# Gated cross-attention and causal layer: a longer prologue, x loaded batch by batch, FFN weights transposed in four parts

### What is the reference?

```python
def reference(x, ctx, mask, g_xattn, g_ffn, Wq, bq, Wk, bk, Wv, bv, W_gate, W_qkv):
    # x (16, 128, 256), ctx (16, 128, 256), mask (16, 1, 256)
    # cross attention over the 256 columns, 16 heads of 8 rows
    xn = layernorm(x)
    q, k, v = Wq @ xn + bq, Wk @ ctx + bk, Wv @ ctx + bv
    m = mask[:, :, :, None] * mask[:, :, None, :]
    dot = m * (q.T @ k) / sqrt(8) - (1 - m) * 1e6           # per head, 256 x 256
    x = x + tanh(g_xattn) * ((softmax(dot) * m) @ v)
    # causal attention over the 128 rows, 16 query heads of 16, one k and v chosen by the gate
    xn = layernorm(x)
    gating = softmax(xn @ W_gate.T)                          # (16, 128, 16)
    q, k, v = split(xn @ W_qkv.T)
    k, v = the head of k and v with the largest gating, v times that gating
    return x + tanh(g_ffn) * (causal_softmax(q @ k.T / 4) @ v)
```

### What was edited?

The pipeline starts one step earlier (-4), and each step takes one batch. Batches enter one head earlier within a step. x is loaded a batch at a time, one batch ahead of ctx, where before 12 batches came in one transfer; its moments are taken two steps before it enters. The weights of the causal layer are loaded in step 1 and transposed in four parts, one at head 10 of each of the steps 4 to 7, in a bank that the output transposes share. The stack of batch s+3 is read in step s, behind the exp scores of batch s-1, where before that of s+2 was read. In head 15 the value copy stands ahead of the exp. The last level of batch 0 is computed ahead of its values, and ScalarE issues half of its level writes. The values have six buffers for five, and their fills, with that of `one_rows`, are spread over the prologue, with a part on VectorE.

```diff
--- before
+++ after
-V_RING = 5
+V_RING = 6
...
         def schedule(cross_step, causal_step):
-            for s in range(-3, B + 2):
+            for s in range(-4, B + 2):
                 cross_step(Batch(s))
...
         def entering(s):
-            if s.c == -1:
-                return [(Batch(2), -6), (Batch(3), 0)]
-            b = s + (3 if s.c < -1 else 4)
-            return [(b, 0)] if live(b) else []
+            return [s + 4] if live(s + 4) else []
...
         def moments_due(s):
 
-            if s.c >= 0:
-                return [s + 4] if live(s + 4) else []
-            return {-3: [Batch(0), Batch(1)], -2: [Batch(2)], -1: [Batch(3)]}.get(s.c, [])
+            if s.c == -4:
+                return [Batch(1), Batch(2)]
+            return [s + 6] if live(s + 6) else []
+
+        FFN_WEIGHTS = 4
+
+        def ffn_weights_due(s):
+
+            return s.c - FFN_WEIGHTS if 0 <= s.c - FFN_WEIGHTS < 4 else None
 
...
+        def write_k_levels(eng, b):
+            for pair, level, n in K_RUNS:
+                eng.dma_start(pairs[b.index][1, pair:pair + n].rearrange("n d r h c -> (d r h) n c"),
+                              qk_levels[:, b.slot(), 1, level:level + 1, :].to_broadcast([P, n, C]))\
+                    .then_inc(levels_out[b.slot()], DMA)
...
+            def load_x(b):
+                sp.dma_start(xs[:, b, :], x[b]).then_inc(x_loaded[b % (2 * RING)], DMA)
+
+            load_x(0)
...
                 sp.dma_start(ctx[:, b.slot(RING), :], ctx_in[b.index]).then_inc(in_loaded[b.slot(RING)], DMA)
                 sp.dma_start(mask_all[:, b.slot(RING), :], mask[b.index].to_broadcast([P, C]))\
                     .then_inc(in_loaded[b.slot(RING)], DMA)
+                if b.c + 1 < B:
+                    load_x(b.c + 1)
 
             def write_levels(b):
...
                 sp.wait_ge(S["qk_low"], b.times(1, 1))
                 for pair, level, n in Q_RUNS:
                     sp.dma_start(pairs[b.index][0, pair:pair + n].rearrange("n d r h c -> (d r h) n c"),
                                  qk_levels[:, b.slot(), 0, level:level + n, :]).then_inc(levels_out[b.slot()], DMA)
-                for pair, level, n in K_RUNS:
-                    sp.dma_start(pairs[b.index][1, pair:pair + n].rearrange("n d r h c -> (d r h) n c"),
-                                 qk_levels[:, b.slot(), 1, level:level + 1, :].to_broadcast([P, n, C]))\
-                        .then_inc(levels_out[b.slot()], DMA)
+                if b.c > 0:
+                    write_k_levels(sp, b)
...
             def load_stack(b):
                 if not live(b):
                     return
 
+                reached(sp, S["scores_exp"], b, H, H - RING * H)
                 sp.wait_ge(levels_out[b.slot()], b.uses(LEVEL_DMAS * DMA, LEVEL_DMAS * DMA))
                 if b.c == 0:
                     sp.wait_ge(S["aug_written"], 2 * LEVELS * DMA)
...
             def cross_step(s):
-                load_max(s)
-                if s.c < 0:
+                if s.c < -1:
+                    load_inputs(s + 6)
+                    write_levels(s + 4)
+                    load_stack(s + 4)
+                if s.c >= 0:
+                    load_max(s)
                     write_levels(s + 3)
+                if s.c >= -1:
+                    load_inputs(s + 6)
+                if s.c >= 0:
                     load_stack(s + 3)
-                elif s.c > 0:
-                    load_stack(s + 2)
-                if s.c >= 0:
-                    write_levels(s + 3)
-                load_inputs(s + 5)
-                if s.c == -2:
-                    load_x(4, B, S["x_rest"])
-                if s.c == -1:
+                if s.c == 1:
                     sp.dma_start(wqkv_rows[:, :, :], W_qkv.rearrange("(n p) c -> p n c", p=P)).then_inc(S["qkv_in"], DMA)
                     sp.dma_start(wgate_rows[:, :], W_gate).then_inc(S["qkv_in"], DMA)
...
-            nc.gpsimd.memset(one_rows[:, :], 1.0).then_inc(S["fill_ready"], 1)
...
             def cross_step(s):
-                for b in moments_due(s):
-                    inverse_std(rstd[:, b.slot(), :], S["norm_stats"], S["rstd_ready"], b)
-                if s.c == -3:
-                    fill_values()
+                if s.c == -4:
+                    fill_values(0, 2)
+                    for b in [Batch(0)] + moments_due(s):
+                        inverse_std(rstd[:, b.slot(RING), :], S["norm_stats"], S["rstd_ready"], b)
+                if s.c in (-2, -1):
+                    fill_values(2 * (s.c + 3), 2 * (s.c + 4))
                 if s.c == -1:
                     fill_causal()
-                for new, _ in entering(s):
+                for new in entering(s):
...
-                    pool.wait_ge(S["v_added"], new.times(1, 1))
...
+                    if new.c > 0:
+                        place_values(new)
+                    if s.c > -4:
+                        for b in moments_due(s):
+                            inverse_std(rstd[:, b.slot(RING), :], S["norm_stats"], S["rstd_ready"], b)
                     pool.wait_ge(S["qk_mid"], new.times(2, 2))
                     nc.gpsimd.tensor_tensor(levels[:, :, 2, :], qk_rest[:, :, :], levels[:, :, 1, :], ALU.subtract)\
                         .then_inc(S["qk_low"], 1)
+                    if new.c == 0:
+                        place_values(new)
...
-            def turn_ffn_weights():
-
-                pe.wait_ge(S["qkv_in"], 2 * DMA)
-                for part, bank in enumerate((bank_exp[0], bank_exp[1], BANK_PV)):
+            def turn_ffn_weights(s, part):
+
+                if part == 0:
+                    pe.wait_ge(S["qkv_in"], 2 * DMA)
+                pe.wait_ge(S["x_updated"], s.c - 1)
+                if part < 3:
                     for c in range(PT):
                         for t in range(PT):
-                            last = nc.tensor.transpose(psum[:, bank, c * C + t * P:c * C + (t + 1) * P],
+                            last = nc.tensor.transpose(psum[:, BANK_D, c * C + t * P:c * C + (t + 1) * P],
                                                        wqkv_rows[:, part * PT + t, c * P:(c + 1) * P], ident[:, :])
-                for c in range(PT):
-                    last = nc.tensor.transpose(psum[:, BANK_C, c * H:(c + 1) * H],
-                                               wgate_rows[:, c * P:(c + 1) * P], ident[0:H, 0:H])
+                else:
+                    for c in range(PT):
+                        last = nc.tensor.transpose(psum[:, BANK_D, c * H:(c + 1) * H],
+                                                   wgate_rows[:, c * P:(c + 1) * P], ident[0:H, 0:H])
                 last.then_inc(S["wf_transposed"], 1)
...
-                    if h == 4 and s.c == 0:
-
-                        pe.wait_ge(S["maxT_copied"], 1)
-                        turn_ffn_weights()
-                    for new, off in entering(s):
-                        if h == 6 + off:
-                            if s.c == 0:
-                                pe.wait_ge(S["wf_copied"], 5)
+                    if h == 10 and ffn_weights_due(s) is not None:
+                        turn_ffn_weights(s, ffn_weights_due(s))
+                    for new in entering(s):
+                        if h == 5:
                             project_qk(new, s if live(s) else None)
-                        if h == 9 + off:
+                        if h == 8:
                             project_v(new)
-                    if h == 7 and s.c == -3:
+                    if h == 7 and s.c == -4:
                         turn_mask()
                     if h == 0 and live(out_b):
+                        if ffn_weights_due(s + -1) is not None:
+                            pe.wait_ge(S["wf_copied"], PT + ffn_weights_due(s + -1))
                         turn_outputs(out_b)
...
+                def copy_ffn_weights(part):
+                    act.wait_ge(S["wf_transposed"], part + 1)
...
+                        copy(wgT[:, :, :], psum[:, BANK_D, 0:PT * H].rearrange("p (c h) -> p c h", c=PT))\
+                            .then_inc(S["wf_copied"], 1)
...
+                    if h == 15 and live(before):
+
+
+                        act.wait_ge(S["pv_done"], before.times(4, 4))
+                        copy(pv_out[:, :], psum[:, BANK_PV, :]).then_inc(S["pv_copied"], 1)
                     if live(b):
                         act.wait_ge(S["scores_exp"], b.times(H, e + 1))
                         if j == 0:
@@ -861,25 +906,10 @@
                             .then_inc(S["exp_done"], 1)
                     if h == 3 and live(s):
...
-                    if h == 15 and live(before):
-
-
-                        act.wait_ge(S["pv_done"], before.times(4, 4))
...
+                    if h == 12 and ffn_weights_due(s) is not None:
+                        copy_ffn_weights(ffn_weights_due(s))
+                    for new in entering(s):
+                        n = h - 5
...
-                        n = h - 10 - off
```

(137 more changed lines are left out.)

11 lines of the change are left out of this document (4 added, 7 removed).

### What does the profiler show before the change?

How to read it: one execution, slowest core, us unless ns; L and a number is a source line. 1 busy time by engine, 2 the same in 40 slices (tenths; PEclk the granted TensorE clock), 3 DMA queues, 4 the chain that set the end, 5 groups by cost and what they waited for, 6 DMA issues and landing times.

```text
span 480.6 us, 9285 instructions
## 1 busy us (share of the span) xinstructions
PE 381.6 (79%) x3206; PEld 178.7 (37%) x3206; DVE 363.9 (76%) x939; ACT 267.2 (56%) x620; POOL 171.5 (36%) x298
## 2 busy tenths in 40 slices
PE   3335459889888899888987779987999989989865
PEld 2222033334333334333432233444445445445431
DVE  7214719899989997899988872267999999999951
ACT  2301126787768785778766756454555555545432
POOL 6823304342334332333210001113555555555433
PEclk9999999999989997899989999799999999999965
DMA  3389850775446753477535302202233233223200
GB/s 113 112 164 194 163 157 1 164 147 122 119 109 163 164 131 83 118 165 150 116 82 111 71 4 51 50 1 52 51 94 93 62 90 94 63 70 100 79 14 32
DMA packets 61792, 47.06 MB, mean 98 GB/s; under 512 B 19784, under 2 KB 57114, under 8 KB 61746
## 3 DMA queue, kind: packets, MB, share of 16 engines
q1 hardware_dynamic: 61746, 46.47, 41.3%
HBM read 27.84 MB, written 17.92 MB: 95 GB/s over the span
## 4 chain that ended last, share of the span: by engine, by line
PE 38%; DVE 27%; ACT 9%; DMA 9%; issue 7%; POOL 5%; SPq 4%; POOLq 0%; DVEq 0%; ACTq 0%
PE psum L633 10%; DVE neg_max_f L1168 8%; PE psum L592 8%; DMA stacks<-aug_pairs 5%; ACT probs L860 3%; PE psum L618 3%; POOL qk_rest L491 3%; ACT qk_levels L830 3%; DVE kv_one L1235 3%; PE psum L650 2%; DVE kv_sel L1229 2%; DVE neg_max L1068 2%; PE psum L573 2%; DVE kf_rows L1140 2%; DMA wgate_rows<-in_L_ffn_W_gate 2%
## 5 line engine op out<-in xcount | busy, mean ns | idle before, releaser
L1068 DVE TENSOR_REDUCE neg_max<-psum 128x2 f32<-128x512 f32 x256 | 166.4, 684 | 53.7 <-PE psum L592 52.8
L860 ACT ACTIVATE probs<-psum 128x512 f32<-128x512 f32 x256 | 144.6, 595 | 44.7 <-PE psum L618 42.1
L592 PE MATMUL psum<-stacks 54*128 54x256 bf16 x512 | 97.2, 295 | 33.3 <-DMA stacks<-aug_pairs 22.6
L618 PE MATMUL psum<-stacks 57*128 57x256 bf16 x512 | 95.2, 284 | 0.7
L633 PE MATMUL psum<-probs,v_cols 128*32 128x256 f32 x1024 | 85.4, 407 | 6.5 <-ACT pv_out L830 6.5
L592 PEld LDWEIGHTS psum<-stacks 54*128 54x128 bf16 x512 | 33.0, 97 | 101.2 <-DVE neg_max L1068 48.4
L1168 DVE TENSOR_REDUCE neg_max_f<-psum 128x4 f32<-128x512 f32 x64 | 43.6, 688 | 11.5 <-PE psum L764 11.5
L487 POOL TENSOR_TENSOR qk_f<-qk_raw,mask_all 128x512 f32<-128x512 f32 x16 | 20.3, 1269 | 85.1 <-ACT qk_raw L830 82.4
L521 POOL TENSOR_SCALAR_AFFINE_SELECT probs_f<-probs_f 128x512 f32<-128x512 f32 x64 | 40.8, 649 | 23.2 <-ACT probs_f L926 20.4
L926 ACT ACTIVATE probs_f<-psum 128x512 f32<-128x512 f32 x64 | 36.3, 595 | 6.3 <-PE psum L779 5.2
L830 ACT ACTIVATE qk_raw<-psum,bias_col 128x256 f32<-128x256 f32 x32 | 14.7, 470 | 37.9 <-PE psum L574 37.9
(11 more groups left out here) (130 smaller groups left out, 607.6 us busy)
## 6 DMA issues: line engine op xcount, KB each, us to landing
stacks<-pairs SPq DMA_DIRECT2D x32, 384.0 KB
pairs<-qk_levels SPq DMA_DIRECT2D x32, 192.0 KB, 4.6
pairs<-qk_levels SPq DMA_DIRECT2D x32, 128.0 KB, 4.6
qf_levels<-qf_lev SPq DMA_DIRECT2D x32, 96.0 KB, 1.9
qf_stack<-qf_levels SPq DMA_DIRECT2D x16, 192.0 KB, 2.9
ctx<-in_ctx SPq DMA_DIRECT2D x16, 128.0 KB, 4.4
mask_all<-in_mask_Bx1x_fk SPq DMA_DIRECT2D x16, 128.0 KB, 4.3
pairs<-qk_levels SPq DMA_DIRECT2D x32, 64.0 KB, 4.7
```

Of the source, the lines that this page charges most:

```text
L592: last = mm(psum[:, bank_max[b.times(H, h) % len(bank_max)], t * C:(t + 1) * C], stacks[first:first + MAX_X, b.slot(RING), 0, h // 2, t * ...
L618: last = mm(psum[:, bank_exp[h % 2], t * C:(t + 1) * C], stacks[first:first + ROWS_X, b.slot(RING), 1, h // 2, t * P:(t + 1) * P], stacks[ ...
L860: nc.scalar.activation(probs[:, quad % 2, j, :], psum[:, bank_exp[e % 2], :], ACT.Exp)\
L1068: v.tensor_reduce(out=neg_max[:, nxt.slot(), h % 2, h // 2 * PT:(h // 2 + 1) * PT], in_=psum[:, bank_max[nxt.times(H, h) % len(bank_max)], ...
```

### How fast was the old version?

| | before |
|---|---|
| time, median of 3 | 482.24 us (479.28 to 482.86) |
| profiled execution, its time and its span | 482.32 us, 480.6 us |
| PE, DVE, ACT, POOL busy | 381.6, 363.9, 267.2, 171.5 us |
| DMA bytes, queue q1 | 46.47 MB |
| mean granted TensorE clock | 0.951 |

### What happened to the run time?

The edit saved 4.8% of the run time.

The kernel takes 459.38 us after the change (457.47 to 459.91, 4 runs) and 482.55 us before it (479.28 to 483.48): a ratio of 0.9515, 95% interval 0.9469 to 0.956, 23.2 us less. The profiled executions have spans of 455.7 and 480.6 us, 24.9 us apart.

The account below looks back on a forecast made before the run. The start, a chain of transfers and waits, then the cross-attention steps with VectorE nearly always busy, were taken to bound the kernel. 20 + 1.5 + 3 + 3 - 6 = 21.5 us off 482.2 gave 461 us, range 453 to 470.

Parts of the forecast that it names:

- The start: Steps -1 and 0 fall from 47.4 to 27.5 us, 20 us off; batch 0's path to its stack gives 1.5 more.
- x no longer crowds the transfers: Prologue: with one batch per step x stops crowding the transfers; part of the 20 us off steps -1 and 0.
- batch 0's way to the first reduction: Prologue: batch 0's path to its stack gets shorter by fewer fills and two queues issuing its levels, 1.5 us.
- The weights: Step 0: TensorE's 8.5 us wait for the FFN weights and their one-block turn go; step 0 lasts 14 us.
- Their quarters: Weight turns, now quarters inside full steps, cost about 3 us.
- The value copy: Steady steps: the value product waits 6.5 us in 11 steps for the copy; moving it gives 3 us.
- the floor of VectorE: Steady steps: VectorE, busy 13.12 of 14.00 us, leaves only 0.9 us a step to gain from moving the copy.
- The last cross steps: Last cross steps: VectorE is busy 11.78 of 14.00 as the stack read comes late; reading earlier gives about 3 us.
- The clock: Denser steps get a lower granted clock, costing about 3 us more.
- The way to slower: Held-back stack reads arrive late, 2 us in each of 14 steps: 488 us; slower by over 1% had chance 0.03.

### Why was the prediction right in its time and wrong in its account?

**Main cause.** Three parts of the change together carry nearly all of the 23.2 us. With the value copy (ScalarE's copy of the value product) back behind the exp the kernel lost 8.6 us, with the stack reads two steps ahead 7.1, with the causal weights in one block in step 0 5.2 (sum 20.9); with all three undone it lost 22.0 and took 479.6 us. What is left of the change without them, the longer prologue above all, can't be told from no change (ratio 0.9971, 0.9936 to 1.0007). These are prices inside the changed kernel: part of the copy's 8.6 us takes away a second exp that stands in front of it only in the changed kernel, and the weights' load comes earlier for the longer prologue.

**The start: forecast 21.5 us, measured 10.0.** The prediction took 20 us off step -1 (from the first reduction of row maxima on VectorE to the cast of the maxima that begins step 0) and step 0, because each step takes one batch and x no longer crowds the transfers, and 1.5 us off batch 0's way to the first reduction. The two steps went from 47.4 to 29.2 us, 18.2 less: step 0 took 12.9 us (forecast 14), step -1 16.3 (forecast 13.5). But the first reduction comes 8.2 us later, not 1.5 earlier, so step 1 starts only 10.0 us earlier (68.4 for 78.4).

The first failed step is the way of batch 0, which was to get shorter by fewer fills and two queues. TensorE had its first scores at 35.4 us, before at 30.4. The last level of batch 0 was ready at 18.5 us (before 17.2), but the write of its q levels was issued at 21.2 (before 17.2), and the read of its stack at 26.1 (before 21.6). Until then the transfer queue was at the writes of the mask's levels, for which it waited until 17.0 us (before 11.8), and at three loads. VectorE makes those levels, and it now had two waits for x (1.4 and 1.5 us) and a fill of 1.8 us in front of them, and two slower operations in them (1.6 and 1.5 us for 0.7 each). That these set the delay is read from the trace; no run put them back.

The second is "x no longer crowds the transfers". x is now used two steps before its batch enters, but issued behind the level writes and stack reads of earlier batches, in the one queue, and VectorE waits 5.1, 8.7 and 5.1 us for it. The scores for the first reduction were there from 35.4 us on, and the reduction stood behind that wait and a fill until 39.2. The Trainium skill, PSUM — Partial Sum Buffer, section "Engine vs sequencer instructions", says that the queue of VectorE is a strict FIFO; this trace agrees with its 8.7 us. With x of three batches loaded at the start, the first reduction came 3.6 us earlier and step -1 took 12.3 us, so step 0 started 7.5 us earlier; the wait moved to the next x, and 4.1 us were kept.

**The weights: right about the place, wrong about the size.** They stood in the way in step 0: 8.4 us of it with the block put back, 5.2 us of the time. Moved alone in the kernel before they gave 4.3 us, as another wait of 5.4 us stood behind them. Their quarters were forecast to cost 3 us in all; at full clock the steps 4 to 7 took 14.73, 14.36, 14.37 and 14.18 us in the run with x at the start, 1.0 us more than four steps of 14.17.

**The value copy: 3 us forecast, near what the steps gained, but by another account.** Undisturbed steps went from 14.38 to 14.17 us, 2.3 us in 11 steps. The prediction took them from the wait seen before, 0.6 us in each of 11 steps, cut down by the floor of VectorE. But VectorE is busy 13.28 of 14.17 us, so it isn't the limit. And between the last of the bf16 levels and the copy stands one exp before and after the change; with the copy back behind its exp in the changed kernel there are two, and a step takes 14.66 us. The copy's move takes off the 0.49 us of the second; the 0.2 us below the step before lie ahead of the last level, where ScalarE takes 11.02 us instead of 11.24. So the copy is worth more in the changed kernel than its wait before: 8.6 us. Of these, 6.9 are 0.49 us in 14 steps; the trace of that run shows further losses in step 1 (16.0 us for 13.9) and step 5 (17.5 for 15.5, at a granted clock of 0.80 for 0.89). What the copy's move gives alone in the kernel before wasn't run.

**The last cross steps: right mechanism, size missed.** Forecast 3 us, measured 6.3: the steps 12 to 14 went from 43.1 to 36.8 us, and with the reads put back they took 43.5. But 2.0 of the 6.3 are step 12, which took 12.0 us with the reads put back too (before 14.0, at a granted clock of 0.88). The other 4.3 are the steps 13 and 14, in each of which TensorE waited 2.3 us for a stack before and not at all after. In the run with the reads put back, step 13 took 17.4 us at a granted clock of 0.71, 3.6 us more than before at full clock, so a part of the 7.1 us that this run lost isn't the reads' own length.

**The clock: wrong sign.** Forecast was 3 us lost to a lower granted clock in denser steps. The mean granted clock was 0.951 in the profiled execution before and 0.968 after. Before, the steps 5, 8 and 9 took 15.7, 16.9 and 15.8 us at 0.89, 0.80 and 0.89, 5.2 us above three undisturbed ones; after, step 5 alone, at 0.89, took 15.5, 1.4 above. This difference of 3.8 us is the larger part of the 5.7 by which the steps 1 to 11 got shorter. The stretch from step 15 to the first causal cast went from 37.1 us at 0.86 to 34.2 at 0.91. The clock differs between runs of one kernel too (0.946 to 0.971 after the change), so how much of this belongs to the change stays open.

So 461 us came out near 459.4 by errors that cancel: the start gave 11.5 us less than forecast; the middle steps 5.7 instead of a loss of 3 (the copy's 3 less 6 for quarters and clock), the last steps 3.3 more, and the stretch from step 15 to the first causal cast 2.9 that had no term. That the sum came within 3.4 us of the 24.9 between the two profiled executions is luck.

**The way to slower** was that the stack reads, held back and sharing the transfer engines with x, come late in every step. They didn't: TensorE waits for a stack once, 3.8 us, in the prologue, against 22.6 us in 12 waits before.

### What carries over to other kernels?

When work moves within a pipelined step, count what stands between the operation that closes the loop and its consumer; here one exp of 0.49 us in front of one copy cost 8.6 us, where the longer prologue by itself gave nothing that could be measured. Price a removed wait by what stands right behind it: 13 us of weights in a 26 us step were worth 4 to 5. When a large load is cut into small ones, look where each is issued in the shared queue, and what its consumer holds up: an x of 128 KB behind stack reads and level writes stopped VectorE for up to 8.7 us.

### What was not expected?

- An undisturbed step lasts 14.66 or 14.17 us by the place of one copy on ScalarE, and every engine's busy time in it is the same within 0.02 us (VectorE 13.28 in both).
- The first stack was read 4.5 us later than before, though its levels were ready only 1.3 us later: the small writes of the mask's levels stood in front of it in the queue and came 5.3 us later.
- In the run with late reads a wait of 2.5 us for a stack stood at the head of a step, which then had a granted clock of 0.71 and took 17.4 us instead of 11.6. The wait and the low clock stood together there; that the one brought the other wasn't tested.
